# A fused Perceiver layer: second context's load behind the latent keys' moves, last output-weight load behind the first weighting, last token half turned, copied and subtracted in halves

## The diff under test

SyncE issues context 1's load after the six `klat` moves. It issues `wo3` (and `wf16` behind it) when the first `weighted` is done, where it had waited for the last of the queries. For the last token half, TensorE writes the four transposes into two banks, and ScalarE's copy to `x3h` and VectorE's subtraction to `x3l` go in two parts of 256 columns, each with its own signal; VectorE finishes half 0 (the addition and the signal for the store) before these, and does half 1's reciprocal root and bias after them. The root for a single column is four dependent operations instead of five.

```diff
--- before.py
+++ after.py
@@ -326,6 +326,10 @@
 
             return pr[:, S * g + first:S * g + last]
 
+        def last_turned(i):
+
+            return ps[:, (B_PROJ + 1, B_LAT)[i], 0:TOK].rearrange("p (k c) -> p k c", k=2)
+
         OPIECES = 1 + OG
         def vbank(b, par, i):
 
@@ -370,11 +374,11 @@
                                  ).then_inc(s_latent_values[par], 16)
 
             keys(0, 0)
-            context(1)
             for m in range(NK):
                 sp.wait_ge(s_klst_low, m + 1)
                 for r, g, at, n in blocks_of(m):
                     sp.dma_start(bits(klat[at:at + n, :, g, :]), bits(klst[r:r + n, :, m, :])).then_inc(s_klat, 16)
+            context(1)
             sp.wait_ge(s_klat, 16 * 6)
             latent_keys(0, 0)
             for m in range(0, QTILES, 2):
@@ -461,7 +465,7 @@
             sp.dma_start(wo1[:], A["wob"][:, 8:16, :]).then_inc(s_wo[1], 16)
             sp.wait_ge(s_latents, TT)
             sp.dma_start(wo2[:], A["wob"][:, 16:24, :]).then_inc(s_wo[2], 16)
-            sp.wait_ge(s_queries, 2 * NQUAD)
+            sp.wait_ge(s_weighted, 1)
             sp.dma_start(wo3[:], A["wob"][:, 24:32, :]).then_inc(s_wo[3], 16)
             sp.dma_start(wf16[:], A["wfT"]).then_inc(s_wf, 16)
             for t in range(TT):
@@ -803,9 +807,12 @@
             weighted_high(1)
             for p in range(13, NPAIR):
                 combined_high(p)
-            for t in range(TT):
-                root(6 + t, t, t + 1)
-                turn_out(2, B_PROJ, x3h, t, t + 1)
+            root(6, 0, 1)
+            turn_out(2, B_PROJ, x3h, 0, 1)
+            root(7, 1, 2)
+            for i in range(2):
+                act.wait_ge(s_xn_turned, 2 * TT + 2 + i)
+                act.copy(x3h[:, 2 * i:2 * i + 2, P:TOK], last_turned(i)).then_inc(s_xnT, 1)
 
         @block.vector
         def _(dve):
@@ -821,8 +828,11 @@
                 va, sd, rr, nt = (c[:, lo:hi] for c in cols)
                 dve.wait_ge(s_sd, n)
                 link(dve.reciprocal(rr, sd))
-                link(dve.tensor_tensor(nt, rr, rr, ALU.mult))
-                link(dve.tensor_tensor(nt, nt, va, ALU.mult))
+                if hi - lo == 1:
+                    link(dve.scalar_tensor_tensor(out=nt, in0=va, scalar=rr, in1=rr, op0=ALU.mult, op1=ALU.mult))
+                else:
+                    link(dve.tensor_tensor(nt, rr, rr, ALU.mult))
+                    link(dve.tensor_tensor(nt, nt, va, ALU.mult))
                 link(dve.tensor_scalar(nt, nt, -0.5, 1.5, ALU.mult, ALU.add))
                 link(dve.tensor_tensor(rr, rr, nt, ALU.mult))
 
@@ -1175,13 +1185,25 @@
 
                 dve.tensor_scalar(xn[:, t, :], xs[:, t, :], mv[:, t, 0:1], None, ALU.subtract).then_inc(s_xn, 1)
                 dve.tensor_scalar(va[:, t:t + 1], mv[:, t:t + 1, 1], LN_EPS, None, ALU.add).then_inc(s_var, 1)
-                inverse_root(6 + t, t, t + 1)
-                turn_low(2, B_PROJ, x3h, x3l, t, t + 1)
-                link(dve.tensor_tensor(xs[:, t, :], xs[:, t, :], bias[:], ALU.add))
-            for t in range(TT):
+                if t == 0:
+                    inverse_root(6, 0, 1)
+                    turn_low(2, B_PROJ, x3h, x3l, 0, 1)
+                    link(dve.tensor_tensor(xs[:, 0, :], xs[:, 0, :], bias[:], ALU.add))
+
+            def finish(t):
+
                 dve.wait_ge(s_product, 2 * TT + t + 1)
                 dve.scalar_tensor_tensor(out=xs[:, t, :], in0=ps[:, B_S + t, :], scalar=rr[:, t:t + 1],
                                          in1=xs[:, t, :], op0=ALU.mult, op1=ALU.add).then_inc(s_residual, 1)
+
+            finish(0)
+            for i in range(2):
+                c = slice(2 * i, 2 * i + 2)
+                dve.wait_ge(s_xnT, 2 * TT + 2 + i)
+                dve.tensor_tensor(x3l[:, c, P:TOK], last_turned(i), x3h[:, c, P:TOK], ALU.subtract).then_inc(s_xnT_low, 1)
+            inverse_root(7, 1, 2)
+            link(dve.tensor_tensor(xs[:, 1, :], xs[:, 1, :], bias[:], ALU.add))
+            finish(1)
 
         @block.tensor
         def _(pe):
@@ -1595,18 +1617,33 @@
                 else:
                     product(1, t, 0, HP)
             pe.wait_ge(s_wf_exact, 1)
-            for t in range(TT):
-                c = slice(P * t, P * t + P)
-                if t == 1:
-                    turn(2, B_PROJ, 1, 2)
-                pe.wait_ge(s_xnT, 2 * TT + t + 1)
-                for half in (x3h, x3l):
-                    if half is x3l:
-                        pe.wait_ge(s_xnT_low, TT + t + 1)
-                    for k in range(KC):
-                        mm = pe.matmul(ps[:, B_S + t, :], half[:, k, c], wf[:, k, :],
-                                       start=(k == 0 and half is x3h), stop=(k == KC - 1 and half is x3l))
-                mm.then_inc(s_product, 1)
+
+            def feed(t, half, k):
+
+                return pe.matmul(ps[:, B_S + t, :], half[:, k, P * t:P * t + P], wf[:, k, :],
+                                 start=(k == 0 and half is x3h), stop=(k == KC - 1 and half is x3l))
+
+            pe.wait_ge(s_xnT, 2 * TT + 1)
+            for k in range(KC):
+                feed(0, x3h, k)
+            pe.wait_ge(s_xnT_low, TT + 1)
+            for k in range(KC):
+                mm = feed(0, x3l, k)
+            mm.then_inc(s_product, 1)
+            pe.wait_ge(s_xn, 3 * TT)
+            for k in range(KC):
+                tr = pe.transpose(last_turned(k // 2)[:, k % 2], xn[:, 1, P * k:P * k + P], ident[:])
+                if k % 2:
+                    tr.then_inc(s_xn_turned, 1)
+            for k in range(KC):
+                if k % 2 == 0:
+                    pe.wait_ge(s_xnT, 2 * TT + 2 + k // 2)
+                feed(1, x3h, k)
+            for k in range(KC):
+                if k % 2 == 0:
+                    pe.wait_ge(s_xnT_low, TT + 2 + k // 2)
+                mm = feed(1, x3l, k)
+            mm.then_inc(s_product, 1)
 
 
 def lay_out(a):
```

## The computation

```python
# x (8, 32, 512), ctx_4096 (8, 512, 512), all float32 but the last layer's weights (float16)
x = x + _L0_xattn_ref(_layernorm(x), ctx_4096, Wq, Wk, Wv, Wo)   # 16 heads of 96, 4 key/value heads
x = x + _L0_attn_ref(_layernorm(x), wq_a, q_norm_w, wq_b, wkv_a, kv_norm_w, wkv_b, wo)  # 32 heads, causal
x = x + (_layernorm(x) @ weight.T + bias)

# in _L0_xattn_ref: hidden = concat([context, latents], axis=1); attention of the latents to hidden
#   q = latents @ Wq.T, k = hidden @ Wk.T, v = hidden @ Wv.T; out = softmax(q k / sqrt(96)) v @ Wo.T
# in _L0_attn_ref: q = rms(x @ wq_a.T) @ wq_b.T;  kv_c, k_pe = split(x @ wkv_a.T);
#   kv_up = rms(kv_c) @ wkv_b.T;  causal softmax over 256 tokens;  out @ wo.T with wo (512, 4096)
```

## Where the time went without the edit

| what | before |
|---|---|
| median of 3 runs | 355.21 us (354.72 to 356.01) |
| profiled execution: its own time, its span | 356.59 us, 354.8 us |
| TensorE matmul busy | 343.3 us (97%), 2345 instructions |
| VectorE, ScalarE, GpSimd busy | 191.4, 129.7, 93.2 us |
| chain that ended last | PE 86%, DVE 7%, DMA 3%, ACT 2%, issue 1% |
| granted TensorE clock | 1.00, all through |
| SyncE issues of `raw` for context 1 | from 21.31 us, four in 2.37 us |
| SyncE issues of `klat<-klst` | from 27.21 us, six in 5.09 us |
| 1 MB context / `klat<-klst` of 64 KB, issue to landing | 4.1 us / 5.1 us (medians) |
| DMA share of the 16 engines, 28 to 32 / 32 to 36 / 305 to 310 us | 1.04 / 0.76 / 0.91 |
| second weighting (`weighted(1)`), 32 matmuls from 327.24 us | 1.12 us in one piece |
| one small operation of VectorE on 128x1, at 348.57 us (L824) | 0.16 us |
| last product of the last layer on TensorE (L1607) | ends at 351.54 us |

### Its profile

One profiled execution on the slowest core, in us unless ns is written; L12 is line 12 of the kernel. 1 busy time (PEld: TensorE's weight loads), 2 busy tenths in 40 slices (PEclk: granted clock), 3 DMA queues, 4 the chain that ended last, 5 costly groups with the idle time before them and its releaser, 6 DMA issues.

```text
span 354.8 us, 6191 instructions
## 1 busy us (share of the span) xinstructions
PE 343.3 (97%) x2345; PEld 299.6 (84%) x2345; DVE 191.4 (54%) x420; ACT 129.7 (37%) x272; POOL 93.2 (26%) x79
## 2 busy tenths in 40 slices
PE   7999899999999999999999999999999999889994
PEld 5899798999999999999999989989877977546583
DVE  3964554434624525435335355246866867876646
ACT  3431223453333324233233346553326433352500
POOL 1454700280320420510500538570000001313000
PEclk9999999999999999999999999999999999999999
DMA  7999343956655244244253475998949300610001
GB/s 241 380 284 232 89 130 123 244 172 170 233 162 157 67 122 127 65 139 109 65 175 81 117 266 128 294 408 334 247 181 396 151 0 2 241 59 0 2 0 59
DMA packets 30488, 57.24 MB, mean 161 GB/s; under 512 B 11008, under 2 KB 14464, under 8 KB 29184
## 3 DMA queue, kind: packets, MB, share of 16 engines
q1 hardware_dynamic: 27920, 54.67, 49.6%
q10 hardware_dynamic: 2544, 2.25, 2.3%
HBM read 37.11 MB, written 4.06 MB: 116 GB/s over the span
## 4 chain that ended last, share of the span: by engine, by line
PE 86%; DVE 7%; DMA 3%; ACT 2%; issue 1%; SPq 0%; ACTq 0%; DVEq 0%
PE ps L1192 59%; PE ps L1319 8%; PE ps L1357 4%; PE ps L1507 4%; PE ps L1331 2%; DMA klat<-klst 2%; PE ps L1485 2%; DMA raw<-in_ctxT 1%; PE ps L1469 1%; PE ps L1470 1%; PE ps L1229 1%; DVE hl L899 1%; PE ps L1412 1%; PE ps L1230 1%; DVE kst L855 1%
## 5 line engine op out<-in xcount | busy, mean ns | idle before, releaser
L477 POOL TENSOR_TENSOR hl<-raw,hh 128x512 fp32r<-128x512 f32 x24 | 31.8, 1342 | 104.1 <-DVE hh L843 104.1
L657 ACT ACTIVATE pr<-ps,small 128x544 f32<-128x544 f32 x32 | 22.9, 715 | 87.1 <-DVE small L932 80.9
L932 DVE TENSOR_REDUCE small<-ps 128x1 f32<-128x544 f32 x32 | 23.1, 723 | 54.6 <-PE ps L1192 54.6
L1192 PE MATMUL ps<-wvh,hh 128*128 128x384 f32 x128 | 44.6, 348 | 0.3 <-ACT v L618 0.2
L1192 PE MATMUL ps<-wvh,hl 128*128 128x384 f32 x128 | 43.0, 336 | 0.0
L1192 PE MATMUL ps<-wvl,hh 128*128 128x384 f32 x128 | 43.0, 336 | 0.0
L1192 PE MATMUL ps<-hh,wkh 128*128 128x512 f32 x84 | 34.0, 405 | 0.3 <-DVE hl L899 0.3
L1319 PE MATMUL ps<-pt,v 128*96 128x128 f32 x256 | 33.2, 272 | 0.0
L1192 PE MATMUL ps<-hl,wkh 128*128 128x512 f32 x84 | 32.9, 391 | 0.0
L1192 PE MATMUL ps<-hh,wkl 128*128 128x512 f32 x84 | 32.8, 390 | 0.0
L1319 PEld LDWEIGHTS ps<-pt,v 128*96 128x96 f32 x256 | 29.7, 163 | 0.1
(11 more groups left out here) (203 smaller groups left out, 753.3 us busy)
## 6 DMA issues: line engine op xcount, KB each, us to landing
wo<-in_wob SPq DMA_DIRECT2D x4, 2048.0 KB, 8.7
raw<-in_ctxT SPq DMA_DIRECT2D x28, 256.0 KB, 4.1
kt<-kst SPq DMA_DIRECT2D x16, 384.0 KB, 4.0
kt<-kst SPq DMA_DIRECT2D x16, 256.0 KB, 3.7
wq<-in_wqT SPq DMA_DIRECT2D x3, 1024.0 KB, 14.7
woxr<-in_woxT SPq DMA_DIRECT2D x3, 1024.0 KB, 9.2
wqb<-in_wqbn SPq DMA_DIRECT2D x1, 3072.0 KB, 11.9
kt<-kst SPq DMA_DIRECT2D x16, 128.0 KB, 4.2
```

The costliest lines, as they stand in the source:

```text
L477: pool.tensor_tensor(hl[par][:, k, :], raw[:, k, :], hh[par][:, k, :], ALU.subtract).then_inc(s_ctx_low, 1)
L657: act.activation(probs(g, 0, KEYS).rearrange("p (a k) -> p a k", a=2), ps[:, sbank(g):sbank(g) + 2, 0:HALF], ACT.Exp, bias=nm[:, g:g + 1], ...
L932: dve.tensor_reduce(nm[:, g:g + 1], ps[:, sbank(g):sbank(g) + 2, 0:HALF], AX.XY, ALU.max, negate=True).then_inc(s_negmax, 1)
L1192: mm = pe.matmul(o, w, m, start=first and i == 0, stop=last and i == 2)
```

## Expected

The prediction took TensorE to bound the kernel, so only its waits and the tail behind it could give time. Sum: 355.2 - 1.6 - 1.1 - 0.3 = 352.2 us, between 351.2 and 354.3.

## Timing with the edit

Faster: a run takes 0.67% less time than it did.

The kernel takes 353.21 us, the median of 5 runs (352.46 to 353.90), where the one before takes 355.21 us, also over 5 runs (354.65 to 356.01). The ratio of the times is 0.9933, with a 95% interval of 0.9917 to 0.9949, which is 1.8 to 2.9 us. The profiled execution took 352.46 us, with a span of 350.6 us. Against the one of before (356.59 us, span 354.8 us) that is 4.1 us less, twice what the medians show: of the kernel before one of the longer executions was profiled, of the kernel after the fastest. So what the two traces show is not yet what the change is worth, and the three parts are looked at one by one.

A forecast was written before the change was run, and what follows sets the result against it.

The forecast's parts named there:

- First term: Latent units: with context 1's load behind the klat moves, TensorE's wait for ScalarE's copy to qst goes, gaining 1.6 us.
- The feared lateness behind the query weights' loads: Latent units: klat stays late behind the query-weight loads; part of the way to 356.5 us, with slower given 0.04.
- Second term: First weighting: 1.40 us of idle before its last matmul goes once wo3's load is moved; up to 1.4, counted as 1.1.
- Third term: Tail on VectorE: first finish before the low part, partly in idle time; end near 352.0 instead of 352.33, gaining 0.3 us.
- The feared other side: Late wo3 load delays instructions or landing for the products and combine(12) by some 3 us or more; 356.5 us, slower 0.04.
- The other fear: The late wo3 load delays the instructions that the products and combine(12) need, by some 3 us or more.

## Afterwards

### Why the prediction was right, and where its terms were off

**The cause of the outcome.** The kernel became 2.4 us faster by the ratio (2.0 by the medians), mainly because the last output-weight load no longer stands ahead of the first weighting, where it delayed a packet of TensorE's own instructions by some 3 us. With that load moved alone the kernel took 354.18 us against 355.90, 1.8 us less (1.1 to 2.5). In all three profiled executions of kernels with the whole load at its old place and TensorE's program unshifted, TensorE stood idle for 1.3 to 1.5 us ahead of the last of the weighting's 32 passes; in the two with the load behind the weighting, it did not. The context load behind the key moves, alone, gave 1.0 us (0.25 to 1.7); the tail gave 0.37 us in the trace, which the timing couldn't tell from nothing.

**The forecast was 352.2 us, and 353.2 us was measured.** It had gains of 1.6, 1.1 and 0.3 us at three places that don't touch. The places and the direction were right, two of the three sizes were off, and in opposite directions: measured alone, the parts of 1.6 and 1.1 us gave 1.0 and 1.8 us (their intervals still reach 1.6 and 1.1). That these two errors cancel in the sum is luck.

**First term, 1.6 us for the latent units: mis-sized.** The mechanism held. With the context's 1 MB behind them, the last key move landed by 33.5 to 34.0 us instead of 36.2 to 37.7 us, and TensorE's wait for ScalarE vanished in every such trace. The feared lateness behind the query weights' loads didn't come: the moves took 2.5 to 2.9 us (medians). What was off was to take the 1.6 us of one trace as the price. With the load at its old place that wait was 1.6, 0.7, 1.3 and 0.0 us in four executions of kernels that differ elsewhere, 0.9 us on average. With the restart behind it, it cost 1.86, 0.93, 1.51 and 0.17 us from the first latent matmul to the next context's copy (25.36 us before, 23.50 us where the load stands behind the moves), 1.1 us on average; the load moved alone gave 1.0 us. A hint stood on the page: the profiled execution took 356.59 us, more than any of the three timed runs (at most 356.01 us). Of the 27 executions of the kernel before that stand beside the experiments, 6 took as long or longer.

**Second term, 1.4 us of idle, counted as 1.1: too small.** The discount was for doubt whether the stretch hung on the load. It did, and its cost was more than the bracket says: from the start of the weighting to the start of the product it was 6.13 us before and 4.38 us after, 1.75 us less, because the last pass has to be started afresh behind the idle stretch and the copies to `och` wait for that pass. The reading "TensorE's instructions arrived late behind the load" is borne out. The page of the profile has DMA queues for instructions, with the same rows before and after (packets, MB, share of 16 engines):

```profile
q8 instruction: 16, 0.26, 0.3%
q14 instruction: 8, 0.07, 0.1%
```

Asked for one microsecond alone, the trace tells when a packet of `q8` starts: from 308 to 309 us before, from 303 to 304 us after, from 306 to 307 us with 1 MB of the load at the old place:

```profile
q8 instruction: 1, 0.02, 5.5%
...
q8 instruction: 1, 0.02, 7.9%
...
q8 instruction: 1, 0.02, 5.6%
```

Narrower windows give the start to a few hundredths of a microsecond. It is the 14th of the 16 packets in every kernel (all in us from the span's start):

| kernel | load issued | 14th packet starts | weighting starts | last pass starts | idle |
|---|---|---|---|---|---|
| before | 303.78 | 308.54 | 308.45 | 310.96 | 1.40 |
| context load moved alone | 301.62 | 306.31 | 306.29 | 308.71 | 1.31 |
| tail alone | 303.14 | 308.00 | 307.81 | 310.40 | 1.48 |
| whole change, 1 MB of the load at the old place | 301.89 | 306.14 | 306.56 | 308.44 | 0.76 |
| load moved alone | 308.31 | 303.91 | 307.09 | in one piece | none |
| whole change | 307.56 | 303.15 | 306.34 | in one piece | none |
| before, two more warm-up matmuls | 304.02 | 303.10 | 308.69 | in one piece | none |
| before, eight more | 305.28 | 302.09 | 309.95 | in one piece | none |

Where the packet starts ahead of the load's issue, TensorE doesn't stand still. Where it starts behind it, it does so 4.3 to 4.9 us behind, about when the weighting starts, and the last pass follows 2.3 to 2.4 us after the packet's start in all four, whether 2.5 MB or 1 MB was loaded. With the load out of the way the packet started 3.2 us ahead of the weighting; counted back from that, an estimate, it was 3.3 us late in the kernel before and 2.8 us late with 1 MB. A wait for data would follow the landing of the load or the weighting's own inputs, not this packet. The profile doesn't name the engine that a queue of instructions belongs to. That `q8` is TensorE's is read from this match; `q14` can't be the one, as its packet came 4.6 to 4.7 us behind the load's issue also in the two kernels with more warm-up matmuls, where TensorE ran on. What rule sets the time at which a packet is asked for isn't shown.

The Trainium skill, "Runtime: NRT & Kernel Launch", section "Instruction fetch mechanics", says that an engine's sequencer fetches the next piece of its program over a DMA queue of its own while it runs the current one, at a cost that is mostly hidden. The packets in the trace agree, and so does "mostly hidden" for 15 of the 16 of `q8`: the list of TensorE's waits has an "issue" row at no other place. Behind a 2.5 MB load, 1.3 to 1.5 us of the 14th showed.

**Third term, 0.3 us for the tail: right, by the trace.** The first finish was put where VectorE had been waiting for ScalarE, and the last one ended 0.37 us sooner relative to the last residual addition. The prediction counted VectorE's operations alone, and that was not the whole of it. Before, TensorE's last product ended 5.65 us behind the start of that addition and VectorE's last finish started 5.69 us behind it; after, it is 5.21 and 5.32 us. Had TensorE's product still ended at 5.65 us, the new order on VectorE would have gained 0.04 us (an estimate from these rows). So the copy and subtraction in halves, which let TensorE start sooner, were needed as well.

**The feared other side didn't come.** The late load of the weights might have held up their first use. It was issued at 307.56 us, 11.0 us ahead of the row of eight matmuls at 318.56 us whose last four are the first to read it, and that row shows no idle time. The other fear was that it would delay the instructions. The next packet of `q8` started at 308.02 us, 0.46 us behind the load's issue, and no "issue" wait stands in the list of TensorE's waits of the kernel after. That is a narrow margin, and nothing in the prediction gave it: in the kernel before, the 14th packet would by the estimate above have started about 1.5 us behind the load's issue, and was held up.

**The sum.** The parts measured alone add up to 1.0 + 1.8 us and the tail's 0.4, 3.2 us; the whole gave 2.4 us (1.8 to 2.9). The intervals of the parts are about 0.7 us each way, so this difference isn't resolved, and whether something is given back when all are together stays open.

### What to carry to other kernels

Hold the profiled execution's time against the timed ones before a wait is priced. Here it lay above them all, and the wait that hung on transfers was larger in it than in the other executions; one trace gives such a wait's size once, and over four it went from 0 to 1.6 us. On one queue, a small transfer that somebody waits for belongs ahead of a large one that is needed much later. Where an engine stands idle and no semaphore explains it, look in narrow windows for the packets of kind "instruction": if one starts just before the idle time ends, and a large load was issued ahead of it, move the load. What follows the stalled group on other engines shows the full cost. At the tail, compare both engines that feed the last operation; a gain on one is worth only what the other leaves.

### What the runs showed of the hardware

- An idle stretch of TensorE that no semaphore explains stood at the same pass of the program in four kernels, and its length went with the load issued some 5 us earlier: 1.31 to 1.48 us with 2.5 MB, 0.76 us with 1 MB, none in the two kernels that issue the load after that pass.
- It follows a packet of 16 KB on queue `q8`, of kind "instruction", and not the end of the load: the next pass started 2.30 to 2.42 us after that packet's start. With 1 MB it lasted until 308.44 us, while the DMA engines had been all but idle since 306 us.
- A packet of instructions can be held up by data: with the load issued ahead, this one started 4.25 to 4.86 us behind the load's issue, by estimate 2.8 to 3.3 us late. The next one, 0.46 us behind the load's issue in the kernel after, showed no wait.
- Two more matmuls at the start of the kernel, 300 us earlier, removed the stretch with the load in place: the packet then started 0.92 us ahead of the load's issue (one execution; with eight more 3.19 us, one execution). The rule of when a packet is asked for isn't known.
- With the same order of transfers, the last key move behind 1 MB of context let its waiter go at times that differed by 1.5 us over four executions (36.2 to 37.7 us), and TensorE's wait that hung on it by 1.6 us.
